# Low halves of the feed-forward weights and of the rank-16 factors on VectorE alone

## The edit

The low halves of chunks 16 to 48 all go to VectorE (before: GpSimd had 16 to 19 and every fourth from 23 on, eleven in all). The low halves of the rank-16 factors go from GpSimd to VectorE as well. GpSimd's program ends with chunk 15. The computation is the same.

```diff
--- before.py
+++ after.py
@@ -98,7 +98,7 @@
 MID_EXT = 3
 
 LOW = ["G", "G", "V", "G", "V", "G", "V", "G", "G", "V", "V", "G"] + ["G"] * 8
-LOW += ["VVVG"[i % 4] for i in range(NCH - len(LOW))]
+LOW = LOW[:NATT] + ["V"] * (NCH - NATT)
 RAW_CYCLE = [f"e{i}" for i in range(LATE_EXT, LATE_EXT + MID_EXT)] + ["b0", "b1"]
 RAW_CYCLE += [f"e{i}" for i in range(EXT_RAW) if not LATE_EXT <= i < LATE_EXT + MID_EXT] + ["b2", "b3"]
 
@@ -1139,31 +1139,8 @@
             rope_sum(RK1 + 1)
             rope_sum(RK1 + 2)
             rope_sum(RK1 + 3)
-            for c in range(O0 + 2, NATT + 3):
+            for c in range(O0 + 2, NATT):
                 split_low(c)
-            pool.wait_ge(ga_hi, 1)
-            nc.gpsimd.tensor_tensor(a_lo[:, :, :], a_raw[:, :, :], a_hi[:, :, :].bitcast(F32),
-                                    ALU.subtract).then_inc(ga_lo, 1)
-
-            def lora_low(b):
-                n = block_width(b)
-                pool.wait_ge(gb_hi, b + 1)
-                rows = slice(0, 32)
-                nc.gpsimd.tensor_tensor(gb_st[b % 2][rows, :, 0:n], gb_raw[b % 2][rows, :, 0:n],
-                                        gb_st[b % 2][rows, :, 0:n].bitcast(F32), ALU.subtract).then_inc(gb_lo, 1)
-
-            lora_low(0)
-            split_low(NATT + 3)
-            lora_low(1)
-            for c in range(NATT + NW, NCH):
-                for b in range(2, NB):
-                    if c == GATE[b] - 2 + NW:
-                        lora_low(b)
-                split_low(c)
-                if c == GATE[2] + NW:
-                    pool.wait_ge(db_hi, 1)
-                    nc.gpsimd.tensor_tensor(db_st[0:32, :], db_raw[0:32, :], db_st[0:32, :].bitcast(F32),
-                                            ALU.subtract).then_inc(db_lo, 1)
 
         @block.vector
         def _(dve):
@@ -1409,6 +1386,7 @@
 
 
             n2, n3 = KC, KC + 1
+            split_low(NATT)
             for h in range(2):
                 dve.wait_ge(used, used_count(O0 + 2 + h))
                 ins = nc.vector.bn_stats(stats[:, n2, h, :], bank[Y_BANK[h]][:, :])
@@ -1442,6 +1420,7 @@
                 ins = nc.vector.scalar_tensor_tensor(out=xres[:, cols], in0=colsum[:, cols], scalar=S12D1, in1=bank[Y_BANK[h]][:, :],
                                                      op0=ALU.mult, op1=ALU.add)
             link(ins)
+            split_low(NATT + 1)
             for h in range(2):
                 cols = slice(h * HALF, (h + 1) * HALF)
                 dve.wait_ge(prod_done, h + 1)
@@ -1461,12 +1440,27 @@
                 dst = (slice(None), slice(KCH * h, KCH * (h + 1)))
                 nc.vector.tensor_tensor(x3T_lo[dst], bank[4 + h][:, :].rearrange("p (k t) -> p k t", k=KCH),
                                         x3T_hi[dst].bitcast(F32), ALU.subtract).then_inc(x3_lo_made, 1)
+            dve.wait_ge(ga_hi, 1)
+            nc.vector.tensor_tensor(a_lo[:, :, :], a_raw[:, :, :], a_hi[:, :, :].bitcast(F32),
+                                    ALU.subtract).then_inc(ga_lo, 1)
+
+            def lora_low(b):
+                n = block_width(b)
+                dve.wait_ge(gb_hi, b + 1)
+                rows = slice(0, 32)
+                nc.vector.tensor_tensor(gb_st[b % 2][rows, :, 0:n], gb_raw[b % 2][rows, :, 0:n],
+                                        gb_st[b % 2][rows, :, 0:n].bitcast(F32), ALU.subtract).then_inc(gb_lo, 1)
+
+            split_low(NATT + 2)
+            lora_low(0)
+            split_low(NATT + 3)
             for h in range(2):
                 cols = slice(h * HALF, (h + 1) * HALF)
                 ins = nc.vector.tensor_scalar(xres[:, cols], xres[:, cols], KDD, None, ALU.add)
             link(ins)
             dve.wait_ge(t_hi, 1)
             nc.vector.tensor_tensor(t_st[64:R3, :], bank[6][64:R3, 0:P], t_st[64:R3, :].bitcast(F32), ALU.subtract).then_inc(t_lo, 1)
+            lora_low(1)
 
             def hidden(b):
                 dve.wait_ge(sil_made, b + 1)
@@ -1492,8 +1486,14 @@
                         hidden(b)
                     if b < NB - 1 and c == GATE[b + 1] + NW:
                         hidden_low(b)
+                    if b >= 2 and c == GATE[b] - 2 + NW:
+                        lora_low(b)
                 if c < NCH:
                     split_low(c)
+                if c == GATE[2] + NW:
+                    dve.wait_ge(db_hi, 1)
+                    nc.vector.tensor_tensor(db_st[0:32, :], db_raw[0:32, :], db_st[0:32, :].bitcast(F32),
+                                            ALU.subtract).then_inc(db_lo, 1)
             hidden_low(NB - 1)
```

## The computation

```python
x = x + attn(layernorm(x), Wq, Wk, Wv, Wo)                 # rotary embedding, softmax
x = x + fake_quant(layernorm(x)) @ fake_quant(ctx)
y = layernorm(x)
gate = y @ gate_w.T + (y @ gate_a.T) @ gate_b.T            # up: the same with up_w, up_a, up_b
hidden = silu(gate) * up
x = x + hidden @ down_w.T + (hidden @ down_a.T) @ down_b.T
```

## Where the time went without the edit

| | |
|---|---|
| device time, median of 3 runs | 366.21 us (362.27 to 366.59) |
| span of the profiled execution, slowest core | 359.3 us (cores: 354.0 to 359.3) |
| TensorE busy | 333.2 us (93%) |
| VectorE busy | 250.3 us (70%), 292 instructions |
| ScalarE busy | 185.9 us (52%) |
| GpSimd busy | 169.6 us (47%), 64 instructions |
| chain that ended last | TensorE 66%, VectorE 20%, DMA 5%, ScalarE 4% |
| granted TensorE clock, 215 to 230, 230 to 245, 245 to 290 us | 0.89, 0.77, 1.00 |
| mean of a low half, VectorE in the feed-forward part and GpSimd over all | about 3.5 us and 4.9 us |

### One profiled run, no edit

One profiled execution on the slowest core, in us unless ns is written; L12 is line 12 of the kernel. 1 busy time (PEld: TensorE's weight loads), 2 busy tenths in 40 slices (PEclk: granted clock), 3 DMA queues, 4 the chain that ended last, 5 costly groups with the idle time before them and its releaser, 6 DMA issues.

```text
span 359.3 us, 4574 instructions; the slowest of 8 cores (354.0 to 359.3 us)
## 1 busy us (share of the span) xinstructions
PE 333.2 (93%) x1755; PEld 266.7 (74%) x1755; DVE 250.3 (70%) x292; ACT 185.9 (52%) x249; POOL 169.6 (47%) x64
## 2 busy tenths in 40 slices
PE   7699999699999999999999996598899979999996
PEld 7588888488888767777667773357679859897993
DVE  2875993849945234256547986868977999889972
ACT  1627626336204534364347884436768774777720
POOL 0450565438423950777003105555652893576750
PEclk9688888868888888875559998869999998999999
DMA  6991196716116002033497999951499999940001
GB/s 156 327 350 72 43 313 229 227 66 236 51 66 210 26 15 104 0 123 62 90 221 203 336 329 324 346 207 44 178 322 330 326 350 298 353 158 0 3 0 58
DMA packets 15702, 64.23 MB, mean 179 GB/s; under 512 B 1760, under 2 KB 3616, under 8 KB 11072
## 3 DMA queue, kind: packets, MB, share of 16 engines
q1 hardware_dynamic: 15680, 63.94, 55.3%
HBM read 60.46 MB, written 0.52 MB: 170 GB/s over the span
## 4 chain that ended last, share of the span: by engine, by line
PE 66%; DVE 20%; DMA 5%; ACT 4%; issue 3%; POOL 1%; SPq 0%; DVEq 0%; ACTq 0%
PE bank L500 31%; PE bank L814 8%; PE bank L544 7%; PE bank L554 5%; DVE base_lo L1182 3%; PE bank L606 3%; DMA base_raw<-watt 3%; DVE c_raw L1266 3%; DVE ext_lo L1182 3%; PE bank L570 3%; DVE xres L1466 2%; DMA xtile<-x 2%; PE bank L527 2%; ACT w_hi L845 2%; PE bank L721 1%
## 5 line engine op out<-in xcount | busy, mean ns | idle before, releaser
L1089 POOL TENSOR_TENSOR base_lo<-base_raw,w_hi 128x2048 fp32r<-128x2048 f32 (+1 forms) x14 | 68.7, 4914 | 62.5 <-ACT w_hi L854 25.8
L1089 POOL TENSOR_TENSOR ext_lo<-ext_raw,w_hi 128x2048 fp32r<-128x2048 f32 (+1 forms) x8 | 38.6, 4827 | 55.9 <-ACT w_hi L845 30.5
L1182 DVE TENSOR_TENSOR ext_lo<-ext_raw,w_hi 128x2048 fp32r<-128x2048 f32 (+2 forms) x15 | 53.2, 3577 | 4.1 <-ACT w_hi L845 4.1
L845 ACT ACTIVATE w_hi<-base_raw 128x2048 fp32r<-128x2048 f32 (+1 forms) x23 | 43.9, 1917 | 21.9 <-DMA base_raw<-watt 15.1
L500 PE MATMUL bank<-w_hi,xT_hi 128*128 128x512 f32 x144 | 46.2, 450 | 0.0
L845 ACT ACTIVATE w_hi<-ext_raw 128x2048 fp32r<-128x2048 f32 (+2 forms) x21 | 39.6, 1885 | 10.4 <-PE bank L765 4.8
L500 PE MATMUL bank<-w_hi,xT_lo 128*128 128x512 f32 x144 | 43.9, 433 | 0.0
L500 PE MATMUL bank<-base_lo,xT_hi 128*128 128x512 f32 x144 | 42.5, 436 | 0.0
L1182 DVE TENSOR_TENSOR base_lo<-base_raw,w_hi 128x2048 fp32r<-128x2048 f32 (+1 forms) x12 | 35.5, 2974 | 4.7 <-ACT w_hi L845 4.7
L1273 DVE TENSOR_REDUCE neg_max<-bank 128x1 f32<-128x512 f32 x32 | 22.0, 687 | 23.9 <-PE bank L544 23.3
L913 ACT ACTIVATE pT_hi<-bank 128x512 f16<-128x512 f32 x32 | 19.1, 598 | 34.3 <-PE bank L554 34.2
(11 more groups left out here) (168 smaller groups left out, 613.2 us busy)
## 6 DMA issues: line engine op xcount, KB each, us to landing
base_raw<-watt SPq DMA_DIRECT2D x16, 1024.0 KB, 6.8
ext_raw<-wgu SPq DMA_DIRECT2D x14, 1024.0 KB, 11.5
ext_raw<-wdown SPq DMA_DIRECT2D x7, 1040.0 KB, 9.5
base_raw<-wgu SPq DMA_DIRECT2D x6, 1024.0 KB, 10.4
base_raw<-wdown SPq DMA_DIRECT2D x4, 1040.0 KB, 10.6
c_raw<-ctx SPq DMA_DIRECT2D x8, 512.0 KB, 8.2
gb_raw<-gu_b SPq DMA_DIRECT2D x5, 384.0 KB, 9.1
xtile<-x SPq DMA_DIRECT2D x6, 256.0 KB, 13.3
```

The costliest lines, as they stand in the source:

```text
L845: nc.scalar.activation(w_hi[:, c % NW, 0:width(c)], raw(c)[:, 0:width(c)], ACT.Copy).then_inc(w_hi_made, 1)
L1089: nc.gpsimd.tensor_tensor(low(c)[:, 0:n], raw(c)[:, 0:n], w_hi[:, c % NW, 0:n].bitcast(F32), ALU.subtract).then_inc(low_made["G"], 1)
L1182: nc.vector.tensor_tensor(low(c)[:, 0:n], raw(c)[:, 0:n], w_hi[:, c % NW, 0:n].bitcast(F32), ALU.subtract).then_inc(low_made["V"], 1)
```

## A guess before measuring

From the end of attention a chain through TensorE and VectorE was taken as the bound, later TensorE alone. Savings of 4.0 + 3.4 + 2.7 + 0.8 = 11 us of 366 gave 355.5 us, range 351 to 360.5.

## Timing with the edit

| | before | after |
|---|---|---|
| device time, median (range), 4 runs each | 364.24 us (362.0 to 366.59) | 348.29 us (347.66 to 349.14) |
| span of the profiled execution | 359.3 us | 346.1 us (cores: 343.0 to 346.1) |
| start of the last attention scaling to the end of the span, median of 8 cores | 141.8 us | 129.1 us |
| TensorE, VectorE, GpSimd busy | 333.2, 250.3, 169.6 us | 328.7, 239.5, 88.7 us |

A forecast was written before the change was run, and what follows sets the result against it.

The forecast's parts named there:

- The two holds: Behind attention, the last attention scaling and a clamp wait for GpSimd's operation; they give back 4.0 and 3.4 us.
- the two held additions: Behind the third layernorm, two additions of 128x512 take 7.58 us; moved work of about 7.3 replaces that, no gain.
- The base: Whole kernel: the time the saving was taken from, 11 us of 366.
- The wait in the feed-forward part: Feed-forward blocks: TensorE's one wait for a low half, 2.9 us, goes; counted as 2.7 in the sum.
- The first two fall into idle gaps: Behind attention: the first two low halves moved to VectorE fall into its idle gaps of 2.4 and 2.6 us.
- The rival: Five feed-forward blocks: serial VectorE delivers late, 2 us each, leaving about 365, no change; within 2% given 0.21.

## Afterwards

### Why the direction was right and the time too high

**The main cause.** The kernel became faster because GpSimd's subtractions no longer hold up VectorE where TensorE waits for VectorE: from the last attention scaling to the end it takes 129.1 us instead of 141.8 (median of the cores). With every low half left on VectorE and only two unused subtractions put on GpSimd, the last attention scaling took 3.44 us instead of 0.29 and the clamp 2.90 instead of 0.43, and the stretch from that scaling to the end grew by 5.5 us for 5.6 us of holds; what else changed in it, up to 1.3 us each way, cancels in the median. With only the first four feed-forward low halves and the first rank-16 factors given back to GpSimd it grew by 9.4 us, and with only the later ones given back by 3.5. The held scaling and clamp end 0.15 to 0.3 us after GpSimd's operation: 221.93 after 221.78 for the scaling before the change, 201.90 after 201.75 and 212.26 after 211.97 with the unused subtractions. What the two engines contend for, no run shows.

**The two holds: right.** The prediction read the long last attention scaling and the long clamp as VectorE held by GpSimd, and gave 4.0 us for the one and 3.4 for the other; they fell from 4.27 to 0.29 us and from 3.81 to 0.43. That the two held additions would give nothing was nearly right too: 7.58 us became 0.86, but the low halves now done ahead of them fill the time, and from the third layernorm's low part to the rank-16 input it is 8.8 us instead of 9.1.

**The base: the step that failed, and most of the miss.** The forecast of 355.5 us took 11 us off the median of 366.2, while the saving had been read from an execution with a span of 359.3. Where both are given, a device time is about 1.8 us above the longest span (347.88 and 346.1 in the changed kernel), so that execution took an estimated 361.1 us, close to the lower two of the four measured times (362.0 and 362.3), and the sum belonged there: about 350 to 351 us. That is 4 to 5 of the 7 us by which the forecast of 355.5 lay above the measured 348.3. The other 2 to 3 us are savings that the sum had too small: between the profiled executions the span fell by 13.2 us, not 11.

**The clock behind the waits: left out.** The sum counted the waits alone. Before, TensorE's granted clock fell to 0.79 and 0.64 (windows from 222 to 238 us) around the two holds, and to 0.50 (298 to 300 us) behind the 2.9 us wait in the second feed-forward block. There 24 matmuls took 5.60 us; at 1.00, after the change, 36 of them take 5.78, so 24 take 3.85. Before and after (start, us, line):

```profile
296.82 5.60 PE bank L814 x24
```

```profile
281.36 5.78 PE bank L814 x36
```

After, the granted clock is 1.00 in all these places, where TensorE waits 1.6 us at most instead of 2.9 to 4.0. What sets the clock, no run shows: at the end of the changed kernel it fell without a wait.

With the first four low halves and the first factors alone given back to GpSimd the stretch was 9.4 us longer, against 7.4 and some small stalls forecast. From the scaling to the third layernorm all six cores compared were 8.9 to 9.0 us behind the changed kernel. The two holds are 7.4 of it, and 1.5 to 1.6 are left, which fit the clock: behind the second hold TensorE was granted 0.50, and from the second write of the codes to the next statistics the slowest core took 8.8 us instead of 7.2. The rest up to 9.4 is small terms of both signs, among them a third hold in the layernorm of up to 0.4 us. What a lower clock costs seems to depend on what VectorE has to do meanwhile, which was not tried alone: with the two unused subtractions the clock fell to 0.60 and 0.66, but there VectorE did a low half behind each hold, and five of eight cores lost only 0.2 to 0.4 us beyond the holds.

**The wait in the feed-forward part: right, its size a balance.** The prediction gave 2.7 us for TensorE's one wait for a low half. With the later low halves alone given back to GpSimd the stretch is 3.5 us longer: 2.85 us of wait and about 1.6 of slower matmuls behind it, less about 0.9. That difference fits the end of the kernel, where five of the eight cores then ran faster than the changed kernel's (4.1 to 4.9 us for the last matmuls instead of 5.6 to 6.4); on the other three the stretch is 4.7 to 5.0 us longer.

**"The first two fall into idle gaps": only in part.** The prediction gave the first two moved low halves no cost, since VectorE had gaps of 2.4 and 2.6 us there. In the changed kernel both lie on the chain of what ended last:

```profile
218.50 2.20 DVE ext_lo L1159
...
227.94 2.29 DVE ext_lo L1159
```

Before, TensorE worked at a lower clock in the stretches of these gaps (0.79 and 0.64). At full clock (1.00 granted from 216 us on) it is ready sooner: the output projection's last matmul began at 219.81, and the statistics that need it only at 220.61, behind the low half. A little of the gain is given back there; how much was not tried alone.

**The rival did not happen.** That VectorE, now serial, would be late in each feed-forward block: without the holds a low half takes it 2.25 us on average, and in the changed kernel TensorE never waited for one.

### What to carry to other kernels

A VectorE row that takes about ten times its twin's time (4.27 us for 0.28, 3.81 for 0.42) and ends with an operation of GpSimd was a hold here, not work: price it in full where TensorE waits for that row. Here VectorE took over GpSimd's work and was still busy for less time (239.5 us for 250.3), and a fill on GpSimd held the clamp (1.09 us for 0.43) but not the scaling (0.29), while a subtraction held both (2.90 and 3.44). Look at what TensorE's clock loses behind each wait (0.79, 0.64 and 0.50 granted before the change) and whether another engine has work to fill that time, and subtract a saving from the execution it was read in, not from the median of others.

### What the runs showed of the hardware that was not expected

One held instruction did not get its turn after one operation. With the later feed-forward low halves given back to GpSimd, a low half of VectorE began at 277.47 while an operation of GpSimd ran until 279.22, and GpSimd's next one, begun at 279.19 and ended at 283.87, went ahead of it: by these times 6.4 us of waiting, and 8.6 us in all for a low half that takes 2.3.

In the changed kernel TensorE had worked without a wait since 245 us, and its granted clock still fell from 1.00 to 0.50 during the last 10 us, on every core (0.50 from 338 to 340 us on all eight). Two windows of the slowest core (start:end and length, busy time and instructions of TensorE, its weight loads, VectorE, ScalarE and GpSimd, then the granted clock, DMA share, GB/s), and the last matmuls of the chain (start, us, line) after and then before:

```profile
336.00:338.00 2.00, 2.00 (x6) 0.95 (x6) 0.71 (x2) 0.27 (x1) 0.00 (x0) 0.82 0.00 0
338.00:340.00 2.00, 2.00 (x6) 1.36 (x5) 0.00 (x0) 0.00 (x0) 0.00 (x0) 0.50 0.00 0
```

```profile
336.74 3.10 PE bank L814 x6
...
340.40 1.76 PE bank L814 x3
```

```profile
352.17 2.13 PE bank L814 x6
...
354.61 1.06 PE bank L814 x3
```

These nine matmuls take 4.9 us instead of 3.2. The kernel before shows the fall on some cores only (from 350 to 352 us 0.50 on cores 3 and 5, 1.00 on the other six). Why it comes was not tried.
